# Issuing striped scores in fours, with whole units of products between them

## The chip, the cores and the metric

The kernel runs on one core of a Trainium2 chip. The metric is the device time of one execution in microseconds. The engines have short names in the profile: PE is TensorE (PEld its weight loads), DVE is VectorE, ACT is ScalarE, POOL is GpSimd, SP is SyncE.

## The reference, cut to what matters

The whole is one layer of three blocks: a cross attention of 512 queries to 8192 context rows, a self attention with a tanh gate, and a quantised feed-forward block, each added to x. The change lies in the cross attention alone:

```
q = x @ Wq.T + bq                      # x is layer-normed first
k = context @ Wk.T + bk                # context: (2, 8192, 384)
v = context @ Wv.T + bv
attn = jnp.einsum('bihd,bjhd->bhij', q, k) * SCALE     # 16 heads of 32
attn = jax.nn.softmax(attn, axis=-1)
out = jnp.einsum('bhij,bjhd->bihd', attn, v)
```

The kernel does it in two passes over the context. Pass 1 (`project_context`) makes keys and values, stores them, and finds the row maxima of approximate scores, from which the softmax's shifts come. Pass 2 (`attend`) loads keys and values again and does the softmax and the product. Only pass 1 is touched.

## The kernel before, in words

Pass 1 walks over 32 chunks of 512 context rows, 16 of each of the two batches (`every_chunk`: a loop of two chunks a turn, and the last two written out). In a chunk, TensorE has two kinds of work.

Products (`products`, L404 and L410) make the keys and values of the next chunk: eight units of nine matmuls of 128 rows by 512 columns. Units alternate between keys (to `p_ps[0]`) and values (to `p_ps[1]`), and the nine matmuls of a unit accumulate in one PSUM bank. ScalarE evacuates a finished unit (L356 keys, L360 values), and VectorE makes the keys' low part (`low_keys`, L462). A key unit's first product waits until the low part of the one before is done, a value unit's until the evacuation of the one before is.

Scores (`scores`, L430) are 32 units a chunk, of two matmuls each. A matmul uses 32 rows of the array, one head, so the four matmuls of two following units lie in four different stripes of rows. A unit fills two PSUM banks, one of three slots `s_ps[SLOTS[n]]`. It first waits until the unit that had the slot before has been read:

```
SLOTS = [(n + 2) % 3 for n in range(NS)]
tenant = max(k for k in range(-NS, n) if SLOTS[k % NS] == SLOTS[n])
```

Within a chunk this tenant is the unit three before. Who reads a unit is set by `BY_ACT`: of each eight units, numbers 0, 2, 4, 6 and 7 are copied to SBUF by ScalarE as bf16 (`copy_scores`, L368) and numbers 1, 3 and 5 are reduced to their maximum by VectorE (`reduce_scores`, L468). VectorE also merges two copies at a time into a running maximum (`merge`, L477), ten merges a chunk; a copy into one of the two buffers waits for the merge that last read it. ScalarE makes the high part of a later chunk's context once per chunk (`high_part`, L110), GpSimd the low part (L118), SyncE stores keys and values and loads context.

The order of the work on each engine is written out by hand, in 16 cycles `y` per chunk. A cycle is two score units; every second one is followed by an evacuation on ScalarE, and every fourth by a low part on VectorE. After the 16th chunk VectorE folds the batch's running maxima (`fold`, L495 to L508) and starts afresh. The last chunk has no next one, so it has no products. The waits are counters that each engine's instructions raise, and each engine works through its own list in order.

Of the kernel before, what the change touches and what calls it, by code (L numbers as in the profile page):

```python
# [230 lines left out]
def project_context(nc, ident, context, bkT, kh_d, kl_d, v_d, shift_h_d, shift_l_d):  # L231
# [7 lines left out]
    with ExitStack() as ctx:  # L239
# [3 lines left out]
        CYCLES = NS // 2  # L243
# [33 lines left out]
        NPROD = 2 * G * KC * len(PASSES)  # L277
# [4 lines left out]
        def by_act(n):  # L282

            return sum(BY_ACT[:n % NS]) + n // NS * NA

        def every_chunk(eng, b, body, peeled, first=0):


            for cb in range(first):
                body((b * NCH + cb) // 2, cb % 2, None, cb)  # L290
            with eng.Fori(first // 2, (NCH - peeled) // 2) as i:
                for s in range(2):
                    body(i + b * (NCH // 2), s, None, None)
            for cb in range(NCH - peeled, NCH):
                body((b * NCH + cb) // 2, cb % 2, (B - b) * NCH - cb - 1, cb)

        def exists(left, ahead):

            return left is None or left >= ahead

        with nc.Block() as block:
            @block.sync
            def _(sp):
                sp.dma_start(bk[:, :], bkT).then_inc(bk_loaded, 16)
                kh_v, kl_v, v_v = (a.rearrange("(b g c) p n -> b c p g n", g=G, c=NCH) for a in (kh_d, kl_d, v_d))

                for s in range(2):
                    context.load(sp, 2 + s, s)
                for b in range(B):
                    def chunk(i, s, left, cb):  # L310
                        c = i * 2 + s

                        sp.wait_ge(kl_done, (c + 1) * G + KL_CREDIT)
                        sp.dma_start(kh_v[b, c - b * NCH], kh[:, s, :, :].bitcast(F32)).then_inc(k_stored[s], 16)
                        sp.dma_start(kl_v[b, c - b * NCH], kl[:, s, :, :].bitcast(F32)).then_inc(k_stored[s], 16)
                        sp.wait_ge(v_copied, (c + 1) * TPC + V_CREDIT)
                        sp.dma_start(v_v[b, c - b * NCH], vs[:, s, :, :, :].rearrange("p g t d -> p g (t d)")).then_inc(v_stored[s], 16)
                        if exists(left, 4):
                            sp.wait_ge(low_split, (c + 3) * KC)
                            context.load(sp, c + 4, s)  # L320

                    every_chunk(sp, b, chunk, 4)
                for part, to, done in ((shift_h, shift_h_d, split_h), (shift_l, shift_l_d, split_l)):
                    sp.wait_ge(done, 1)
                    sp.dma_start(to.rearrange("b r q -> (b r) q"), part[:, :].bitcast(F32)).then_inc(shift_stored, 16)
                sp.wait_ge(shift_stored, 32)
                for s in range(2):
                    sp.wait_ge(k_stored[s], B * NCH // 2 * 32)
                    sp.wait_ge(v_stored[s], B * NCH // 2 * 16)
# [61 lines left out]
            @block.tensor  # L391
            def _(pe):
                def products(c, s, n):

                    u, r = divmod(n, UNIT)
                    k, (wp, cp) = r // len(PASSES), PASSES[r % len(PASSES)]
                    if n == 0:
                        pe.wait_ge(low_split, (c + 1) * KC)
                    t = u // 2
                    first, final = r == 0, r == UNIT - 1  # L400
                    if u % 2 == 0:
                        if first:
                            pe.wait_ge(kl_done, c * G + (t + KL_CREDIT))
                        last = pe.matmul(p_ps[0][:, :], wk[wp][:, k, t * P:(t + 1) * P], cxp[cp][:, s, k, :],  # L404
                                         start=first, stop=final)
                        done = k_done
                    else:
                        if first:
                            pe.wait_ge(v_copied, c * TPC + (t + V_CREDIT))
                        last = pe.matmul(p_ps[1][:, :], cxp[cp][:, s, k, t * P:(t + 1) * P], wv[wp][:, k, :],  # L410
                                         start=first, stop=final)
                        done = v_done
                    if final:
                        last.then_inc(done, 1)

                def scores(c, s, b, n):

                    r, pair = divmod(n, PAIRS)
                    g, q = divmod(r, TPS)
                    if n == 0:  # L420
                        pe.wait_ge(k_copied, (c + 1) * G)

                    tenant = max(k for k in range(-NS, n) if SLOTS[k % NS] == SLOTS[n])
                    if BY_ACT[tenant % NS]:
                        pe.wait_ge(s_copied, c * NA + (by_act(tenant + 1) + COPY_CREDIT))
                    else:
                        pe.wait_ge(s_reduced, c * ND + (tenant + 1 - by_act(tenant + 1) + REDUCE_CREDIT))
                    for e in range(2):
                        rows = slice((pair * 2 + e) * HD, (pair * 2 + e + 1) * HD)
                        last = pe.matmul(s_ps[SLOTS[n]][:, e, :], qh[rows, b * G + g, q * P:(q + 1) * P],  # L430
                                         kh[rows, s, g, :], start=True, stop=True)
                    last.then_inc(s_done, 1)

                for n in range(NPROD):
                    products(0, 0, n)
                for b in range(B):
                    def chunk(i, s, left, cb):
                        c = i * 2 + s
                        for y in range(CYCLES):
                            scores(c, s, b, 2 * y)  # L440
                            scores(c, s, b, 2 * y + 1)
                            if exists(left, 1):
                                for k in range(y * NPROD // CYCLES, (y + 1) * NPROD // CYCLES):
                                    products(c + 1, 1 - s, k)

                    every_chunk(pe, b, chunk, 2)

                pe.wait_ge(mx_turned, B)
                pe.transpose(s_ps[0][:, 0, 0:P], mx_rows[:, :], ident[:, :]).then_inc(row_done, 1)
# [1244 lines left out]
```

## Time and profile before

| what | value |
|---|---|
| median of 3 runs | 2789.31 us (2788.49 to 2789.78) |
| the profiled execution | 2784.93 us |
| its span, first to last instruction | 2783.1 us |
| mean granted TensorE clock | 0.952 |
| TensorE matmul busy | 2503.6 us (90%), x12550 |
| TensorE weight loads busy | 1197.3 us (43%) |
| VectorE busy | 2249.1 us (81%) |
| ScalarE busy | 2067.9 us (74%) |
| GpSimd busy | 164.0 us (6%) |

Busy time is from one execution on the profiler. Matmuls overlap one another in the array, so the busy time of TensorE counts a stretch as busy from the first start to the last end; what a matmul costs is read better from the starts of those that follow each other. On VectorE and ScalarE, too, an instruction may start a little before the recorded end of the one ahead of it. Numbers of a row in the timeline are the start, the length up to the end of the last of the merged instructions, and how many were merged.

### The profile page before, as it was taken

To read this page: it belongs to the slowest core of one execution; us is meant where nothing else is said; L and a number is where in the kernel's file an instruction comes from. 1 tells how busy PE (TensorE), PEld (TensorE's weight loads), DVE (VectorE), ACT (ScalarE), POOL (GpSimd) and SP (SyncE) were. 2 spreads that over 40 slices of the span, in tenths; PEclk is the share of its full clock that TensorE was granted. 3 is DMA by queue.
4 is the path that set the end of the run, shared out by engine and by line. 5 is a ranking of instruction groups with operands and counts; after the bars stand their busy time and mean duration, and the time that the engine had idled before them with its cause. 6 is when DMAs were issued, how large, how long until landed. Compare 5 with 4: busy or idle time off the path is not lost. (4 is left out here: it accounts for less than half of the span.)

```text
span 2783.1 us, 40356 instructions
## 1 busy us (share of the span) xinstructions
PE 2503.6 (90%) x12550; PEld 1197.3 (43%) x12553; DVE 2249.1 (81%) x1721; ACT 2067.9 (74%) x2263; POOL 164.0 (6%) x143
## 2 busy tenths in 40 slices
PE   6999999989999985999999999999999965769595
PEld 3555555545555542333333333333333323622272
DVE  3799999989999996879898989888999966250386
ACT  2788888868888874878887888888888842446176
POOL 1111111111111100000000000000000011000100
PEclk9999999989999987999999999999999987989788
DMA  4343343333333324464545545455544431065000
GB/s 174 124 149 113 127 156 113 125 113 139 132 118 138 129 91 106 115 178 117 126 120 121 121 117 128 117 121 121 132 118 116 121 132 46 1 197 105 20 1 31
DMA packets 156577, 317.83 MB, mean 114 GB/s; under 512 B 15440, under 2 KB 15696, under 8 KB 154960
## 3 DMA queue, kind: packets, MB, share of 16 engines
q1 hardware_dynamic: 155984, 312.85, 39.1%
q0 software_dynamic: 528, 4.19, 0.4%
q8 instruction: 31, 0.51, 0.1%
q14 instruction: 34, 0.28, 0.0%
HBM read 199.42 MB, written 117.57 MB: 114 GB/s over the span
## 5 line engine op out<-in xcount | busy, mean ns | idle before, releaser
L780 ACT ACTIVATE a_pr<-a_sps 128x1024 f32<-128x1024 f32 x1024 | 993.4, 1023 | 195.4 <-PE a_sps L683 178.0
L820 DVE TENSOR_TENSOR a_total<-a_pr,a_total 128x2048 f32<-128x2048 f32 x440 | 1008.6, 2292 | 112.4 <-ACT a_pr L780 77.2
L368 ACT ACTIVATE c_copied<-c_sps 128x1024 bf16<-128x1024 f32 x640 | 628.1, 1024 | 177.3 <-PE c_sps L430 119.2
L683 PE MATMUL a_sps<-a_qs,a_ks 98*128 98x512 f32 x2048 | 619.2, 424 | 29.3 <-DMA a_ks<-keys_low 19.7
L683 PEld LDWEIGHTS a_sps<-a_qs,a_ks 98*128 98x128 f32 x2048 | 348.1, 190 | 506.6 <-ACT a_pr L780 437.5
L696 PE MATMUL a_ops<-a_pr,a_v 128*32 128x512 f32 x4096 | 548.7, 608 | 0.3 <-ACT a_pr L780 0.3
L468 DVE TENSOR_REDUCE c_direct<-c_sps 128x2 f32<-128x1024 f32 x384 | 465.9, 1220 | 63.8 <-PE c_sps L430 63.3
L430 PE MATMUL c_sps<-c_kh,context_qh 32*128 32x512 f32 x2048 | 332.5, 503 | 40.6 <-ACT c_copied L368 18.4
L477 DVE TENSOR_TENSOR c_top<-c_copied,c_top 128x2048 bf16<-128x2048 bf16 x300 | 365.0, 1217 | 3.8 <-ACT c_copied L368 0.9
L404 PE MATMUL c_pps<-context_parts,context_wk 128*128 128x512 f32 x1152 | 336.9, 420 | 14.1 <-DVE c_kl L462 8.0
L410 PE MATMUL c_pps<-context_wv,context_parts 128*128 128x512 f32 x1152 | 336.8, 420 | 0.0
L430 PEld LDWEIGHTS c_sps<-c_kh,context_qh 32*128 32x128 f32 x2048 | 130.2, 185 | 268.4 <-issue 138.1
L404 PEld LDWEIGHTS c_pps<-context_parts,context_wk 128*128 128x128 f32 x1152 | 198.6, 189 | 106.4 <-issue 52.9
L410 PEld LDWEIGHTS c_pps<-context_wv,context_parts 128*128 128x128 f32 x1152 | 198.9, 190 | 89.8 <-issue 60.4
L118 POOL TENSOR_TENSOR context_parts<-context_cx,context_parts 128x512 fp32r<-128x512 f32 x90 | 115.5, 1283 | 818.6 <-DVE c_top L477 732.7
L696 PEld LDWEIGHTS a_ops<-a_pr,a_v 128*32 128x32 f32 x4096 | 80.9, 108 | 190.6 <-issue 189.1
L462 DVE SCALAR_TENSOR_TENSOR c_kl<-c_pps,c_bk,c_kh 128x512 fp32r<-128x512 f32 x128 | 95.4, 745 | 19.9 <-ACT c_kh L356 19.9
L1365 ACT ACTIVATE r_res<-r_s,r_bias 128x1024 f32<-128x1024 f32 x64 | 71.0, 1113 | 46.3 <-PE r_s L1334 46.3
L356 ACT ACTIVATE c_kh<-c_pps,c_bk 128x512 fp32r<-128x512 f32 x128 | 87.6, 684 | 13.4 <-PE c_pps L404 13.4
L1381 DVE TENSOR_TENSOR self_fT<-r_o,self_gT 128x512 f32<-128x512 f32 x8 | 5.5, 691 | 103.9 <-PE r_o L1353 103.9
L360 ACT ACTIVATE c_vs<-c_pps 128x512 f32<-128x512 f32 x128 | 77.4, 605 | 4.7 <-PE c_pps L410 4.7
L1086 PE MATMUL s_pps<-s_wh,s_xT 128*128 128x512 f32 x192 | 62.7, 409 | 9.4 <-DVE s_xT L1058 9.4
(193 smaller groups left out, 1391.3 us busy)
## 6 DMA issues: line engine op xcount, KB each, us to landing
a_ks<-keys_high SPq DMA_DIRECT2D x256, 256.0 KB, 3.8
keys_high<-c_kh SPq DMA_DIRECT2D x32, 1024.0 KB, 4.5
keys_low<-c_kl SPq DMA_DIRECT2D x32, 1024.0 KB, 6.7
values<-c_vs SPq DMA_DIRECT2D x32, 1024.0 KB, 8.5
a_ks<-keys_low SPq DMA_DIRECT2D x128, 256.0 KB, 4.6
a_v<-values SPq DMA_DIRECT2D x128, 256.0 KB, 2.7
context_cx<-in_context SPq DMA_DIRECT2D x32, 768.0 KB, 4.4
a_qs<-queries_high SPq DMA_DIRECT2D x16, 256.0 KB
```

The lines of the kernel that those rows point to most:

```text
L118: pool.tensor_tensor(self.parts[1][:, s, k, :], self.cx[:, s, k, :], self.parts[0][:, s, k, :].bitcast(F32), ALU.subtract).then_inc(self.l ...
L368: act.activation(copied[:, a // 2 % 2, a % 2, :], s_ps[SLOTS[n]][:, :, :].rearrange("p e k -> p (e k)"), ACT.Copy).then_inc(s_copied, 1)
L404: last = pe.matmul(p_ps[0][:, :], wk[wp][:, k, t * P:(t + 1) * P], cxp[cp][:, s, k, :], start=first, stop=final)
L410: last = pe.matmul(p_ps[1][:, :], cxp[cp][:, s, k, t * P:(t + 1) * P], wv[wp][:, k, :], start=first, stop=final)
L430: last = pe.matmul(s_ps[SLOTS[n]][:, e, :], qh[rows, b * G + g, q * P:(q + 1) * P], kh[rows, s, g, :], start=True, stop=True)
L462: dve.scalar_tensor_tensor(out=kl[:, s, u, :], in0=p_ps[0][:, :], scalar=bk[:, u:u + 1], in1=kh[:, s, u, :].bitcast(F32), op0=ALU.add, op1 ...
L468: dve.tensor_reduce(direct[:, s, d, :], s_ps[SLOTS[n]][:, :, :], AX.X, ALU.max).then_inc(s_reduced, 1)
L477: dve.tensor_tensor(to, unit, to, ALU.max).then_inc(merged, 1)
L683: last = pe.matmul(s_ps[SLOTS[u]][:, e, :], ks[:, s, j, t * P:(t + 1) * P], qs[:, r, j, :], start=True, stop=True)
L696: last = pe.matmul(o_ps[rows, :], v[:, s, t, rows], pr[:, u % NP, e, :], start=opens, stop=False, skip_group_check=True)
L780: act.activation(pr[:, u % NP, :, :], s_ps[SLOTS[u]][:, :, :], ACT.Exp).then_inc(exp_done, 1)
L820: dve.tensor_tensor(to, unit, to, ALU.add).then_inc(summed, 2)
```

## The change

Before, TensorE issued in each of the 16 cycles of a chunk two score units and then four or five products. Now it goes through the cycles two at a time: four score units, and then the nine products of one whole unit. The matmuls, their operands, their waits and their counters stay as they were, and so do the lists of the other engines.

```
--- before.py
+++ after.py
@@ -436,11 +436,11 @@
                 for b in range(B):
                     def chunk(i, s, left, cb):
                         c = i * 2 + s
-                        for y in range(CYCLES):
-                            scores(c, s, b, 2 * y)
-                            scores(c, s, b, 2 * y + 1)
+                        for y in range(0, CYCLES, 2):
+                            for n in range(2 * y, 2 * y + 4):
+                                scores(c, s, b, n)
                             if exists(left, 1):
-                                for k in range(y * NPROD // CYCLES, (y + 1) * NPROD // CYCLES):
+                                for k in range(y * NPROD // CYCLES, (y + 2) * NPROD // CYCLES):
                                     products(c + 1, 1 - s, k)
 
                     every_chunk(pe, b, chunk, 2)
```

## Rows read from the trace of the kernel before

**Rows 1.** Windows: stretch, its length, busy us (instructions) by engine, clock, DMA share, GB/s

```profile
300.00:500.00 200.00, 193.57 (x910) 108.44 (x908) 187.81 (x181) 166.01 (x194) 26.94 (x21) 1.00 0.35 127
```

**Rows 2.** Waits, 300 to 900 us: who waited for whom, total, times, longest

```profile
PEld c_sps L430 <- ACT c_copied L368: 63.0, 149, 0.6
DVE c_direct L468 <- PE c_sps L430: 38.3, 77, 3.4
```

**Rows 3.** Timeline (start, length, engine, line, operation, count, idle before): chunk 0 and 31 begin

```profile
77.52 0.51 PE L430 MATMUL c_sps<-c_kh,context_qh 32*128 32x512 f32 x4
...
1018.88 0.49 PE L430 MATMUL c_sps<-c_kh,context_qh 32*128 32x512 f32 x2
```

**Rows 4.** Timeline, a stretch in the middle of pass 1

```profile
326.59 1.98 ACT L368 ACTIVATE c_copied<-c_sps 128x1024 bf16<-128x1024 f32 x2 [0.92 <-DVE c_top L477]
...
327.61 1.22 DVE L477 TENSOR_TENSOR c_top<-c_copied,c_top 128x2048 bf16<-128x2048 bf16 x1
...
327.67 0.50 PE L430 MATMUL c_sps<-c_kh,context_qh 32*128 32x512 f32 x2 [0.15 <-ACT c_copied L368]
...
328.10 1.20 PE L410 MATMUL c_pps<-context_wv,context_parts 128*128 128x512 f32 x4
...
328.74 1.22 DVE L468 TENSOR_REDUCE c_direct<-c_sps 128x2 f32<-128x1024 f32 x1
...
329.23 0.50 PE L430 MATMUL c_sps<-c_kh,context_qh 32*128 32x512 f32 x4
...
329.66 1.43 PE L410 MATMUL c_pps<-context_wv,context_parts 128*128 128x512 f32 x5
329.85 2.86 ACT L368 ACTIVATE c_copied<-c_sps 128x1024 bf16<-128x1024 f32 x3 [0.69 <-PE c_sps L430]
...
331.01 0.75 DVE L462 SCALAR_TENSOR_TENSOR c_kl<-c_pps,c_bk,c_kh 128x512 fp32r<-128x512 f32 x1
...
331.02 0.50 PE L430 MATMUL c_sps<-c_kh,context_qh 32*128 32x512 f32 x4
```

**Rows 5.** Timeline, scores and the copy that waited for them

```profile
347.94 0.51 PE L430 MATMUL c_sps<-c_kh,context_qh 32*128 32x512 f32 x4
...
348.49 1.02 ACT L368 ACTIVATE c_copied<-c_sps 128x1024 bf16<-128x1024 f32 x1 [0.73 <-PE c_sps L430]
```

**Rows 6.** Timeline, TensorE before the first chunk: whole units of products

```profile
65.18 2.21 PE L404 MATMUL c_pps<-context_parts,context_wk 128*128 128x512 f32 x9
67.23 2.20 PE L410 MATMUL c_pps<-context_wv,context_parts 128*128 128x512 f32 x9
```

**Rows 7.** Timeline, ScalarE's kinds of work one after the other

```profile
319.40 1.48 ACT L110 ACTIVATE context_parts<-context_cx 128x1536 fp32r<-128x1536 f32 x1
...
320.78 1.01 ACT L368 ACTIVATE c_copied<-c_sps 128x1024 bf16<-128x1024 f32 x1
...
321.68 0.69 ACT L356 ACTIVATE c_kh<-c_pps,c_bk 128x512 fp32r<-128x512 f32 x1
...
322.25 2.94 ACT L368 ACTIVATE c_copied<-c_sps 128x1024 bf16<-128x1024 f32 x3
```

**Rows 8.** Timeline, after VectorE has folded the first batch

```profile
571.95 0.88 PE L430 MATMUL c_sps<-c_kh,context_qh 32*128 32x512 f32 x4 [12.11 <-DVE c_direct L468]
...
572.76 2.08 PE L410 MATMUL c_pps<-context_wv,context_parts 128*128 128x512 f32 x4
...
574.77 0.80 PE L430 MATMUL c_sps<-c_kh,context_qh 32*128 32x512 f32 x4
...
575.50 2.50 PE L410 MATMUL c_pps<-context_wv,context_parts 128*128 128x512 f32 x5
575.60 1.94 ACT L368 ACTIVATE c_copied<-c_sps 128x1024 bf16<-128x1024 f32 x2 [1.14 <-PE c_sps L430]
...
577.93 0.80 PE L430 MATMUL c_sps<-c_kh,context_qh 32*128 32x512 f32 x4
```

**Rows 9.** Windows, a stretch of the last chunk, which has no products

```profile
1025.00:1030.00 5.00, 3.02 (x14) 1.28 (x12) 4.44 (x5) 3.60 (x5) 0.00 (x0) 0.50 0.79 293
```

## The prediction

> **What bounds the kernel now.** I read the page's slices first (pass 1 fills them from about 78 to 1019 us, TensorE's granted clock at full but for two dips), then a window of its middle, then who waits for whom, and last the order of single instructions. In the window [rows 1] TensorE is recorded busy for 193.6 of 200 us, VectorE for 187.8 and ScalarE for 166.0, at clock 1.00: three engines close to their limits, none at it. The waits [rows 2] tie them together: in 600 us TensorE's weight loads for scores wait 63.0 us for ScalarE's copies, in 149 places of at most 0.6 us, and VectorE's maxima wait 38.3 us for scores. So what sets the end is a ring: scores fill a PSUM slot, ScalarE or VectorE empties it, and the scores three units later may then use it.
>
> The ring's pace comes from the first scores of chunk 0 and of chunk 31 [rows 3]: 1018.88 - 77.52 = 941.4 us for 31 chunks that carry products. Of this 12.1 us are the one wait while VectorE folds the first batch [rows 8], so a chunk takes (941.4 - 12.1) / 31 = 30.0 us. One chunk is 32 score units and 72 products; I count in quads of four units and nine products, eight to a chunk: 3.75 us a quad.
>
> VectorE's own work in a chunk is 12 maxima and 10 merges at 1.13 us from start to start (327.61 to 328.74), 4 low parts of 0.75 us [rows 4] and a small merge, about 0.1: 22 x 1.13 + 4 x 0.75 + 0.1 = 28.0 us, or 3.50 us a quad.
>
> **The change, part by part.** No instruction is added or removed. Each chunk keeps 64 score matmuls and 72 products, and no queue but TensorE's is reordered; SP's transfers and POOL's splits follow the same counters as before.
>
> *What it removes.* Half the changes between striped scores and full-array products. In [rows 4] a score burst takes 0.43 us until the products behind it start (327.67 to 328.10), and five products 1.36 us until the next scores (329.66 to 331.02). A product alone costs (67.23 - 65.18) / 9 = 0.228 us [rows 6], so the way back to scores costs 1.36 - 5 x 0.228 = 0.22 us. Two units side by side stream one product's time at the least, 0.21 to 0.23 us, so the way out costs about 0.2 us too. One pair of changes fewer per quad saves TensorE 0.2 + 0.22 = about 0.4 us; its quad without waits falls from 2 x 0.43 + 9 x 0.228 + 2 x 0.22 = 3.35 us to about 2.9 us.
>
> *What it adds.* There are three slots. The fourth unit of a quad goes into the slot of the first, in every quad, the first of a chunk included (SLOTS gives units 0 and 3 the same number). The first unit is always an even one, so ScalarE empties it. Before, the first two units were issued and four or five products then ran while ScalarE copied; now nothing stands between the first unit and the fourth, and the nine products are queued behind the fourth's wait. Follow one quad from the start of its first scores, at 0:
>
> - ScalarE, idle, starts the copy 0.55 us after scores begin (347.94 to 348.49) [rows 5].
> - TensorE's waiting scores start 1.08 us after that copy starts (326.59 to 327.67, where the wait on the copy is named) [rows 4]. The fourth unit thus starts at 1.63 us.
> - The products start 0.43 us later, at 2.06 us.
> - Nine products and the way back take 9 x 0.228 + 0.22 = 2.27 us. The next quad starts at 4.33 us.
>
> The next quad can't begin earlier by any other way, since TensorE's queue holds these in this order. That is 4.33 us against 3.75, and the saved 0.4 us is already in it.
>
> *Whether something else is later still.* ScalarE must be free 0.55 us into each quad. Start to start a copy takes 0.90 to 0.98 us, a key evacuation 0.57, the high part 1.38 [rows 7]. Its fullest quad is the first of a chunk: copy at 0.55, value evacuation, copy, high part, done by 0.55 + 2 x 0.95 + 0.57 + 1.38 = 4.40 us, and it is next needed at 4.33 + 0.55 = 4.88: 0.48 us to spare. With two copies at the end of an odd quad, the last ends near 4.04 us, before the next quad's third unit asks for its slot. VectorE's fullest quad holds two maxima and two merges, 4 x 1.13 = 4.52 us from 0.55 on: the next starts 0.2 us late and catches up with its lighter load; no unit that TensorE waits for as the fourth is VectorE's. A copy's wait for the merge that frees its buffer is met in time; in a few quads it moves the second copy from 2.0 to 3.0 us, which still ends before 4.88. If this cover were gone, a half microsecond a chunk would cost 31 x 0.5 = 15 us.
>
> *The folding stretch.* Folding lasts as long as before and TensorE waits for it in the same way; I keep its 12.1 us on both sides (by the walk 9 to 15). Chunk 31 has no products, and its order of scores is unchanged.
>
> *Sum.* 8 x 4.33 = 34.6 us a chunk, against 30.0: 4.6 x 31 = 143 us. The profiled execution took 2784.9 us (1.8 us around its span), so 2928; the median of the runs shown is 4.4 us above it, which gives 2932.
>
> *Bounds.* The added wait has no longer row of its own kind in the steady stretch: 0.6 us is the longest there [rows 2]. Its lower end is therefore 0 us of loss, with TensorE's saving kept; the upper end is the walk with ScalarE's start at 0.62 us (329.23 to 329.85) [rows 4] and the lost cover, 248 x 0.07 + 15 = 32 us more. I take the walk, as each of its terms has a row. On the other side the terms may be short by 0.03 us each, 248 x 0.08 = 20 us less. Own range: 2912 to 2964.
>
> A rule bears on the removed part. The rows show about 0.2 us lost at each change of shape [rows 4, 6]. The Trainium skill, page "TensorEngine Tiling (Array Packing)", section "Key Properties", says that a change of tiling mode drains TensorE, which speaks for the change; the trace agrees with the 0.22 us on the way back. By that rule alone the sum would be a gain, the first rival below. The same page's section "PSUM Bottleneck" warns that tiling quickens TensorE and not the emptying of PSUM, which is the side that the walk takes.
>
> **The rivals.**
> *Faster.* TensorE's lost changes are what holds the ring, and the fourth unit's wait is swallowed because ScalarE finishes the first copy while TensorE is still on units two and three. Place: the fourth scores of each quad. Then VectorE becomes the bound at 28.0 us a chunk: 2.0 x 31 = 62 us less, 2727. For it: VectorE waits 38.3 us in 600 for scores [rows 2]. Against it: units two and three keep TensorE for some 0.5 us, and the copy ends 1.63 us after the quad begins. It decides from the point where the fourth scores start less than 1.63 - (4.33 - 3.75) = 1.05 us into the quad: below that a quad is shorter than before, down to VectorE's 3.50 us.
> *No change.* The products get by the waiting scores, so that TensorE does not stand, and the quad stays at 3.75 us: 2789. Against it: in [rows 4] the products behind the second pair of a waiting burst start only after it (327.67, then 328.10).
> *Much slower through the clock.* In chunk 31, where TensorE issues scores alone and stands between bursts, the granted clock reads 0.50 [rows 9], the 1.2 GHz level; it is low as well after the 12.1 us wait [rows 8]. At that level five products and the way back take 2.43 us and four 2.01, scores hold the products 0.73 us, and ScalarE starts 0.83 us after scores [rows 8]: a quad is 0.83 + 1.08 + 0.73 + (2.43 + 4 x 0.42) = 6.75 us. Always low, that is 248 x 2.42 = 600 us above my forecast, 3532; half the time, 3232. For it: the change makes TensorE stand some 0.9 us in every quad. Against it: nine products at a stretch follow each stand, and the clock of the same engine stayed at 1.00 through waits of 0.6 us in the steady stretch [rows 1, 2].
>
> **How the numbers follow.** Forecast 0.82, faster 0.05, no change 0.03, clock 0.08, and 0.02 for a smaller loss by a mixture. So faster 0.05, same 0.03 (within 0.2%, about what a measurement of this kernel can tell from no change), slower 0.92. The likeliest case is 2932. Since the terms are read from single rows, I widen its own range to 2885 to 2995; that leaves out the faster and the unchanged case, the clock case and a little of the forecast's own tails, under 2 in 10.
>
> **What would show it.** First scores of successive chunks 34.6 us apart; in each quad about 0.9 us of TensorE idle before the fourth scores, named as a wait for ScalarE's copy, some 230 us in all; VectorE's busy share in the middle of the pass down from 0.94 to near 0.81; clock 1.00. I am wrong if that wait is short or named for VectorE, if chunks come at 30 us or less, or if the middle of the pass shows a granted clock under 1.00.

## The result, and the profile after

The changed kernel takes 2943.3 us (median of 4), the kernel before 2788.9 us: a ratio of 1.0545, 95% interval 1.0509 to 1.0582. The forecast was 2932 us. Executions of the changed kernel differ more than those of before: they took 2934.5, 2937.3, 2949.3 (the profiled one) and 3000.8 us, the last at a mean clock of 0.924, where the others had 0.949 to 0.956, and it counts in the median but not in the ratio.

The window that stood in [rows 1], of the kernel after (stretch, its length, busy us and instructions by engine, clock, DMA share, GB/s):

```profile
300.00:500.00 200.00, 157.73 (x783) 96.23 (x782) 163.09 (x156) 144.02 (x167) 23.28 (x18) 1.00 0.30 109
```

All three engines are less busy, TensorE 157.7 us against 193.6 and VectorE 163.1 against 187.8, at the same full clock. Nothing became slower; something waits. The waits of 300 to 900 us, as in [rows 2], say who (who waited for whom, total us, times, longest):

```profile
PEld c_sps L430 <- ACT c_copied L368: 183.0, 145, 1.5
ACT c_copied L368 <- PE c_sps L430: 159.0, 132, 11.7
DVE c_direct L468 <- PE c_sps L430: 120.9, 86, 4.4
PE c_sps L430 <- ACT c_copied L368: 118.6, 131, 1.0
```

The last of these lines in the same window of the kernel before, and in the kernel after for the whole of the 31 chunks (78 to 1184 us):

```profile
PE c_sps L430 <- ACT c_copied L368: 8.6, 35, 0.3
...
PE c_sps L430 <- ACT c_copied L368: 224.9, 247, 1.0
```

TensorE's score matmuls themselves now wait 118.6 us for ScalarE's copies, 8.6 before, and its weight loads 183.0 us, 63.0 before. VectorE waits 120.9 us for scores, 38.3 before. ScalarE and TensorE wait for each other: that is a ring of two engines. The order of instructions shows one turn of it, and the first scores of the next chunk (start, length, engine, line, operation, count, idle before):

```profile
356.56 0.74 PE L430 MATMUL c_sps<-c_kh,context_qh 32*128 32x512 f32 x6
...
357.18 1.02 ACT L368 ACTIVATE c_copied<-c_sps 128x1024 bf16<-128x1024 f32 x1 [0.97 <-PE c_sps L430]
...
358.26 0.50 PE L430 MATMUL c_sps<-c_kh,context_qh 32*128 32x512 f32 x2 [0.96 <-ACT c_copied L368]
...
358.69 2.33 PE L404 MATMUL c_pps<-context_parts,context_wk 128*128 128x512 f32 x9
...
360.95 0.73 PE L430 MATMUL c_sps<-c_kh,context_qh 32*128 32x512 f32 x6
...
391.36 0.74 PE L430 MATMUL c_sps<-c_kh,context_qh 32*128 32x512 f32 x6
```

Three units are issued at once (six matmuls), ScalarE starts the first one's copy 0.62 us later, the fourth unit starts 1.08 us after that and has waited 0.96 us, its products follow after 0.43 us, and nine products and the way back take 2.26 us: 4.39 us. Other quads take 4.30 to 4.32 us, where ScalarE starts after 0.54 us. The chunk is 391.36 - 356.56 = 34.80 us.

A second thing happens after VectorE has folded the first batch, where [rows 8] stood (the same columns):

```profile
649.72 0.88 PE L430 MATMUL c_sps<-c_kh,context_qh 32*128 32x512 f32 x4 [10.78 <-DVE c_direct L468]
...
656.57 1.22 PE L430 MATMUL c_sps<-c_kh,context_qh 32*128 32x512 f32 x6
...
659.21 4.21 PE L404 MATMUL c_pps<-context_parts,context_wk 128*128 128x512 f32 x9
...
690.60 1.22 PE L430 MATMUL c_sps<-c_kh,context_qh 32*128 32x512 f32 x6
...
693.23 3.54 PE L410 MATMUL c_pps<-context_wv,context_parts 128*128 128x512 f32 x9
696.70 0.73 PE L430 MATMUL c_sps<-c_kh,context_qh 32*128 32x512 f32 x6
```

Nine products take 4.21 us there and 2.33 us elsewhere. The granted clock reads 0.50, the 1.2 GHz level, from 642 to 694 us: it fell while TensorE still stood. The quads have their full pace again from 696.70. Seven quads took 696.70 - 649.72 = 47.0 us, where seven at 4.35 us are 30.5: 16.5 us lost. The kernel before was back at full clock between 7 and 8 us after its wait.

The whole adds up. From the first scores of chunk 0 (78.15) to those of chunk 31 (1183.67) it is 1105.5 us, 164 more than the 941.4 of [rows 3]: 31 x 34.80 = 1078.8 for the chunks, 10.8 for the wait at the fold, 16.5 for the lower clock, together 1106.1.

### The profile page after: what moved, and what is told of

It reads as the page before. It is cut to its first block and busy times, and to the rows that moved or that the text cites. A ratio compares the mean times of both kernels' runs of the same rounds, so it can differ in the third digit from the quotient of the medians.

```text
span 2947.5 us, 40359 instructions
## 1 busy us (share of the span) xinstructions
PE 2471.7 (84%) x12553; PEld 1220.6 (41%) x12553; DVE 2254.8 (76%) x1721; ACT 2072.2 (70%) x2263; POOL 164.8 (6%) x143
## 5 line engine op out<-in xcount | busy, mean ns | idle before, releaser
L368 ACT ACTIVATE c_copied<-c_sps 128x1024 bf16<-128x1024 f32 x640 | 642.1, 1027 | 338.2 <-PE c_sps L430 280.9
L404 PE MATMUL c_pps<-context_parts,context_wk 128*128 128x512 f32 x1152 | 306.0, 411 | 6.5 <-DVEq L455 6.5
L410 PE MATMUL c_pps<-context_wv,context_parts 128*128 128x512 f32 x1152 | 306.2, 411 | 0.0
L404 PEld LDWEIGHTS c_pps<-context_parts,context_wk 128*128 128x128 f32 x1152 | 211.4, 192 | 78.5 <-issue 38.3
L410 PEld LDWEIGHTS c_pps<-context_wv,context_parts 128*128 128x128 f32 x1152 | 211.8, 192 | 72.1 <-issue 31.3
```

The source lines that it names most:

```text
L368: act.activation(copied[:, a // 2 % 2, a % 2, :], s_ps[SLOTS[n]][:, :, :].rearrange("p e k -> p (e k)"), ACT.Copy).then_inc(s_copied, 1)
```

## The experiments

The theory: a quad is the ring of a burst's first copy and its fourth unit. The rivals: that it is the length of the bursts and of the products' runs as such; that changes of shape cost nothing; and for the lower clock after the fold, that it was a chance or hangs on something else.

### Bursts of three

```
issued = 0
for size in [3] * 10 + [2]:
    for n in range(issued, issued + size):
        scores(c, s, b, n)
    if exists(left, 1):
        for k in range(issued * NPROD // NS, (issued + size) * NPROD // NS):
            products(c + 1, 1 - s, k)
    issued += size
```

> The order of before with bursts of three score units, the last burst of two, and 6.75 products on average behind each (4.5 behind the last). Theory (the wait of a burst's fourth unit for the copy of its first): three units never meet a slot of their own burst, so that wait is gone, while TensorE changes shape 11 times a chunk and not 16 as in before. TensorE's burst is then 0.43 + 0.21 + 6.55 x 0.228 + 0.22 = 2.35 us, 25.9 a chunk, and VectorE's 28.0 us a chunk bound it: 28.0 to 29.5 us a chunk, 2727 to 2775 us. Rival (longer bursts and longer runs of products starve ScalarE and VectorE, so that time grows with the size of the burst): three lies half way between two and four, about 32.4 us a chunk, 2860 us.

2818.5 us, ratio 1.0113 (1.0096 to 1.0130). Both missed: the theory said faster, the rival 2860. A stretch of its timeline:

```profile
334.77 1.94 ACT L368 ACTIVATE c_copied<-c_sps 128x1024 bf16<-128x1024 f32 x2 [1.64 <-DVE c_top L479]
334.91 0.50 PE L430 MATMUL c_sps<-c_kh,context_qh 32*128 32x512 f32 x2
...
335.84 0.59 PE L430 MATMUL c_sps<-c_kh,context_qh 32*128 32x512 f32 x4 [0.44 <-ACT c_copied L368]
...
346.53 1.94 ACT L368 ACTIVATE c_copied<-c_sps 128x1024 bf16<-128x1024 f32 x2 [1.33 <-DVE c_top L479]
...
347.61 0.49 PE L430 MATMUL c_sps<-c_kh,context_qh 32*128 32x512 f32 x2 [1.02 <-ACT c_copied L368]
```

The wait for copies is still there, inside bursts that were to be free of it: the slot's former unit, now of the burst ahead, is late, because ScalarE itself stood 1.64 or 1.33 us for a merge of VectorE. From 300 to 900 us ScalarE waits 60.3 us for merges, 34.3 before. So a burst that fits the slots takes away most of the loss, and what is left goes with VectorE's list, which is written for cycles of two units. No run changed that list under bursts of three, so that it is the list is argued from these waits and not shown. I had bounded that kernel by VectorE's sum of work, as if its order were free.

### Four products ahead of the fourth unit

```
for size in [3, 1] * (NS // 4):     # scores, then 4 or 5 products
```

> As the changed kernel, but four of the nine products of a quad stand ahead of its fourth score unit, and five behind it. Theory: the four products (0.43 + 4 x 0.228 + 0.22 us) cover the copy of the first unit, so the wait before the fourth unit falls from 0.9 us to under 0.2 us; the quad is TensorE's 3.56 us or somewhat more, 28.5 to 30.5 us a chunk, 2740 to 2800 us, though TensorE changes shape as often as in before. Rival (it is the unequal sizes of the bursts, three and one, that leave VectorE and ScalarE without work): the quad stays above 4 us, 2860 us or more.

2787.95 us, ratio 1.0000 (0.9991 to 1.0010). All the loss is gone, with the same four units and nine products per quad. The starts of four quads:

```profile
340.49 0.74 PE L430 MATMUL c_sps<-c_kh,context_qh 32*128 32x512 f32 x6
...
344.06 1.06 PE L430 MATMUL c_sps<-c_kh,context_qh 32*128 32x512 f32 x6
...
347.99 0.73 PE L430 MATMUL c_sps<-c_kh,context_qh 32*128 32x512 f32 x6
...
351.60 1.08 PE L430 MATMUL c_sps<-c_kh,context_qh 32*128 32x512 f32 x6
```

Quads take 3.57, 3.93 and 3.61 us in turn: the shorter are TensorE's own 3.56 us, and in the longer the third unit starts late (1.06 us for the burst, not 0.74), for a slot that VectorE still reads: 4.6 us of waits for its maxima in 200 us. So with the copy covered the loss is gone. As this run also has bursts of three and one in place of four, it takes the next one, which keeps the bursts of four, to tell the copy from the size of the bursts.

### A shorter first copy, in the new order and in the old

```
width = CH if n % 4 == 0 else 2 * CH
act.activation(copied[:, a // 2 % 2, a % 2, 0:width], ..., ACT.Copy)
```

> The changed kernel with the copy of the first unit of each quad cut to 512 of its 1024 columns (the maxima of that unit's second head are left out). Evacuations of 512 columns take about 0.43 us less than a copy of 1024. Theory: the wait hangs on just this copy, so each quad falls by 0.43 us, 34.8 to 31.4 us a chunk, 248 x 0.43 = 107 us in all: about 2835 us. Rival (the pace is set by the length of the products' run, or by VectorE): ScalarE is idle for long stretches anyway, and the time changes by under 20 us, 2920 us or more.

In this run and its control VectorE also clears the copies' buffer once, ahead of the pass.

2831.8 us (2830.3 to 2832.3), 3 us from the theory's figure.

```profile
336.17 0.73 PE L432 MATMUL c_sps<-c_kh,context_qh 32*128 32x512 f32 x6
336.71 0.60 ACT L369 ACTIVATE c_copied<-c_sps 128x512 bf16<-128x512 f32 x1 [0.50 <-PE c_sps L432]
...
337.36 0.50 PE L432 MATMUL c_sps<-c_kh,context_qh 32*128 32x512 f32 x2 [0.45 <-ACT c_copied L369]
...
340.04 0.76 PE L432 MATMUL c_sps<-c_kh,context_qh 32*128 32x512 f32 x6
```

The copy takes 0.60 us, TensorE's wait falls to 0.45 us, and this quad to 3.87 us. A chunk takes 31.4 us (320.49 to 351.86), as expected, though bursts and runs of products have the lengths of the changed kernel: the copy of the first unit, and not the size of the bursts, sets the pace.

> The kernel before with the same cut of ScalarE's copies to 512 columns as the cut run of the changed kernel (each fourth unit; the maxima of its second head are left out). It is the control for that run. Theory: in the old order this copy is hidden behind the products, and VectorE's 28.0 us a chunk bound what can be won: 0 to 60 us less, 2730 to 2789 us, not 107. Rival (ScalarE's time counts as such in either order): the same 107 us less, 2682 us.

2772.7 us, ratio 0.9940 (0.9926 to 0.9954): 16 us won, not 107. By the shortest executions the cut is worth 104 us in the new order (2934.5 to 2830.3), more than six times as much, because there it lies on the ring.

### Bursts of one: the price of a change of shape

```
for size in [1] * NS:     # 2 or 3 products behind each unit
```

> The order of before with bursts of one score unit and two or three products behind each, so that TensorE changes shape 32 times a chunk and not 16. It prices the change of shape by itself. From the rows of before (0.43 us from scores to products, 0.22 us back, 0.228 a product): a quad is 4 x 0.65 + 9 x 0.228 = 4.65 us, 37.2 us a chunk, 3012 us. Rival (changes of shape are hidden behind VectorE's and ScalarE's work, since no engine is full): 30 us a chunk, 2789 us.

3393.6 us, ratio 1.217. Two quads of the first batch, and the windows ahead of the fold and behind it:

```profile
332.30 0.50 PE L430 MATMUL c_sps<-c_kh,context_qh 32*128 32x512 f32 x2
...
341.52 0.50 PE L430 MATMUL c_sps<-c_kh,context_qh 32*128 32x512 f32 x2
```

```profile
300.00:500.00 200.00, 200.00 (x739) 91.71 (x739) 154.00 (x147) 141.87 (x159) 19.08 (x15) 1.00 0.31 114
...
800.00:1000.00 200.00, 200.00 (x431) 87.52 (x429) 90.58 (x86) 83.53 (x93) 11.50 (x9) 0.50 0.20 73
```

In the first batch a quad takes 9.22 / 2 = 4.61 us, against 4.65 expected: the price of a change of shape is right, and TensorE alone is the bound. Behind the fold the clock reads 0.50 in every window down to 1600 us; a quad of 17 matmuls then takes 200 x 17 / 431 = 7.9 us, and 15 chunks of it cost 15 x 8 x 3.29 = 395 us more; the excess over the expected 3012 us is 382. The clock is low there while TensorE is recorded busy for all of the 200 us. I had thought that TensorE's standing in each quad keeps it low; here it stays low without any wait between the recorded matmuls. The record counts a change of shape as busy, so it does not say how full the array was.

### The new order in one batch only

```
for size in ([4] * (NS // 4) if b == 0 else [2] * (NS // 2)):     # b == 1 in the second run
```

> The new order in the 16 chunks of the first batch alone, the old order in those of the second. Theory (the fourth unit's wait costs 4.8 us a chunk wherever the new order runs, and after VectorE's fold the clock stays at its lower level for some 46 us only because TensorE then stands in every quad): 16 x 4.8 = 77 us more than before, 2866 us; after the fold the old order is running, so the lower level lasts under 10 us as in before, and executions agree within about 5 us. Rival (the long stretch at the lower level was a chance of that one execution, or comes from what ran ahead of the fold): no difference to the next kernel but for one chunk's 4.8 us, and the same spread.

2862.9 us (2861.8 to 2865.1): 74 us more than before, 4.7 us for each of 16 chunks.

> The new order in the chunks of the second batch alone, the old order in the first. Theory: 15 x 4.8 = 72 us for the wait and 10 to 40 us for the stretch at the lower clock after the fold, which ends at a different time in each execution: 2870 to 2900 us, spread 10 us or more between executions, the granted clock after the fold at 0.50 for 20 us or more. Rival (chance, or what ran ahead): 2861 us, executions within 5 us, lower level for under 10 us.

2859.7 us (2859.0 to 2861.1): 71 us, 4.7 us for each of 15 chunks, and, by the times, no long stretch at the lower clock in any execution. The loss goes with the chunks that have the new order and adds up. On the clock the theory missed and the rival's figures held: the new order runs behind this fold, and in the profile the clock was back within the first nine products.

### The clock after the fold

> The changed kernel once more, for its spread. Theory: the time is 2932 us plus what the stretch at the lower clock after the fold costs in that execution, so executions differ by 10 us or more and the longer ones show the lower mean clock; the profile shows that stretch longer than the 8 us of before. Rival (the 46 us of the first profile were a chance): executions agree within 5 us near 2935 us, and the stretch is under 10 us.

2937.1, 2937.3, 2940.4, 2950.1, 2960.1 and 2980.1 us, with mean clocks of 0.953, 0.952, 0.951, 0.947, 0.942 and 0.934: the longer, the lower the clock. The profile is of the one at 2950.1 and has the same seven slow quads, 650.29 to 697.28 us. The first profile was no single chance. That the other long executions lost their time in the same place is argued from their clocks. The execution of 3000.8 us fits too: at 16.5 us lost in 47.0, its 64 us more than 2937 would be some 180 us at half clock, which takes 0.03 off the mean, and its mean is 0.924; this is an estimate from times and clocks alone.

Two more runs changed what stands around the fold:

```
# first: behind the fold (b == 1, chunks 0 and 1 of the batch); second: ahead of it (b == 0, the last two)
for size in ([2] * (NS // 2) if <these two chunks> else [4] * (NS // 4)):
```

> The changed kernel, with the old order in the first two chunks after VectorE's fold. Theory (the lower clock after the fold lasts where quads of four and nine follow it, from one quad to many): with the old order there the clock is back at full within 10 us in every execution, as in before; 2935 - 2 x 4.8 = 2925 us with executions within 6 us of each other. Rival (it hangs on what ran ahead of the fold, or on nothing in the order): executions still differ by 10 us and more.

> The changed kernel, with the old order in the last two chunks ahead of VectorE's fold, and the new one from the fold on, which is what stands around the fold in the run with the new order in the second batch alone (five executions within 2 us). Rival of the run above (what runs ahead of the fold decides): executions within 5 us of each other near 2925 us. Theory of the run above (the order after the fold decides, and those five agreed by chance): executions differ by 10 us or more, the shortest near 2925 us.

2924.8 us (2923.0 to 2928.5) and 2927.9 us (2926.0 to 2928.7). Neither shows a long stretch, so the old order on either side of the fold was enough to be without it in five executions each. The new order behind the fold with the old one ahead of it, here and in the run with the second batch alone, makes ten executions, within 3 us of each other in each run: the order behind the fold brought the long stretch by itself in none of them. In the profile of the second the clock came back within the first run of products, 4.15 us long, though quads of four and nine follow the fold as in the changed kernel:

```profile
638.95 0.88 PE L430 MATMUL c_sps<-c_kh,context_qh 32*128 32x512 f32 x4 [11.77 <-DVE c_direct L470]
...
641.66 4.15 PE L410 MATMUL c_pps<-context_wv,context_parts 128*128 128x512 f32 x9
645.74 0.73 PE L430 MATMUL c_sps<-c_kh,context_qh 32*128 32x512 f32 x6
```

What decides whether the clock rises in the first quad or much later is open. The runs show that it can stay at the lower level for 47 us in the changed kernel and for the rest of the pass with bursts of one.

### Merges ahead of maxima, in the old order and in the new

```
 for y in range(CYCLES):
+    while 2 * ready + 2 <= by_act(2 * y):
+        merge(c, ready, cb == 0)
+        ready += 1
     for n in (2 * y, 2 * y + 1):
         if not BY_ACT[n]:
             reduce_scores(c, s, n)
-    while 2 * ready + 2 <= by_act(2 * y):
-        merge(c, ready, cb == 0)
-        ready += 1
```

> The kernel before, with VectorE's merges of a cycle put ahead of its maxima in its list. The changed kernel's quad is a ring through TensorE and ScalarE; the old order's 30.0 us a chunk is set elsewhere, with VectorE's work at 28.0 us and waits of ScalarE's copies for merges (34.3 us in 600) and of VectorE for scores (38.3 us). Theory: merges that are ready go first, ScalarE gets its buffers sooner, VectorE fills its gaps, and a chunk falls to 28.3 to 29 us, 31 to 53 us less: 2735 to 2757 us. Rival (VectorE is not what holds the old order; the maxima come later and hold TensorE's slots longer): 2789 us or more.

2747.4 us, ratio 0.9856 (0.9841 to 0.9871): faster than both kernels. Its window and one of its waits:

```profile
300.00:500.00 200.00, 196.98 (x948) 111.36 (x946) 196.27 (x188) 174.75 (x203) 26.70 (x21) 1.00 0.38 138
```

```profile
DVE c_direct L468 <- PE c_sps L430: 2.5, 5, 1.1
```

VectorE is busy 196.3 of 200 us, ScalarE's waits for merges no longer appear in the list of 300 to 900 us, and VectorE's waits for scores fall from 38.3 to 2.5 us. A chunk falls from 30.0 to 28.7 us. So the old order was held by the order of VectorE's own list, and the new pace lies 0.7 us a chunk above the 28.0 us that I took for VectorE's floor.

> The changed kernel with the same edit of VectorE's list. Theory: VectorE has 34.8 - 28.0 = 6.8 us a chunk to spare and does not stand in the ring, so the pace does not change, 34.8 us a chunk, and the shortest execution stays within 3 us of 2935 us. Rival (VectorE's merges hold ScalarE's copies in the new order too): 20 us less or more.

2937.4 us (2933.5 to 2939.9), ratio 1.0534 (1.0519 to 1.0548): the shortest is 1 us from the shortest of the changed kernel. From 300 to 500 us TensorE is busy for 157.73 us, to the digit as without the edit. The edit that wins 40 us in the old order wins nothing in the new one, since VectorE does not stand in that ring. These five executions have the new order on both sides of the fold and, by their times, no long stretch at the lower clock either.

## Why the prediction was right, and where it was off

- *The wait of the fourth unit.* Right in place, cause and size. The steps of the walk measured 0.54 or 0.62, 1.08, 0.43 and 2.26 us; forecast were 0.55, 1.08, 0.43 and 2.27. The wait is named for ScalarE's copy and lasts 0.88 to 0.96 us, 224.9 us in 247 places where some 230 us were forecast, and VectorE's busy share fell to 0.815, where 0.81 was. The covered order (2788 us) and the cut copy (2832 us, its control 2773) show that it is this wait.
- *The sum of a chunk.* 34.80 us against 34.6. The term that was short is ScalarE's start after the scores: I took the smaller of the two values that the rows showed, and half of the quads have the larger. That is 31 x 0.16 = 5 us; with the rounding to 4.6 us a chunk, the 143 us of the sum were 149.5.
- *What TensorE saves.* A change of shape costs what the rows gave, as the bursts of one show (4.61 us a quad, 4.65 expected). It was in the sum, and the wait takes more than it gives. The rival that counted only this saving fell, since TensorE's free time was not what the ring lacked. The Trainium skill, page "TensorEngine Tiling (Array Packing)", section "Key Properties", says that a change of tiling mode drains TensorE; the trace agrees, with the 4.61 us a quad of the bursts of one.
- *Cover by ScalarE and VectorE.* It held: ScalarE was free at the head of each quad, and VectorE's list did not matter (merges first changed nothing in the new order). The second copy that waits for a merge starts 2.97 us into its quad (330.54 to 333.51), where 3.0 was forecast.
- *What bounds the kernel before.* I called it a ring of scores and readers through the slots. Merges first shows that the order of VectorE's list held some 1.3 of the 2.0 us between 30.0 and VectorE's 28.0. The sum used the measured 30.0 us, so nothing of the forecast hung on this.
- *The folding stretch.* This step failed. I kept its 12.1 us on both sides; the wait itself was 10.8 us, but behind it the lower clock took 16.5 us in the profiled execution, and in others, by their times, between next to nothing and some 45 us (2935 to 2980 us) or, if the longest belongs here, some 65 (3000.8). I had the clock as a rival for the whole pass, with TensorE's standing in each quad as its ground. It came at the fold alone: the middle of the pass, with a wait of some 0.9 us in every quad, stayed at 1.00, so the ground was wrong. That the forecast is within 3 us of the shortest execution is partly luck: the chunks were 6.5 us short, and 4.4 us added for the median of before made up most of that.
- *The rivals.* Faster by 62 us: the fourth scores would have had to start within 1.05 us, and started at 1.61 to 1.70. No change: no products passed the waiting scores. The clock for the whole pass: 1.00 in its middle. One ground against it was misread: the waits of 0.6 us in [rows 2] are those of weight loads, and the matmuls stood at most 0.3 us. The clock stayed at 1.00 through waits of 0.96 us all the same. The rival's price of a quad at the lower level was good, 6.75 us against 6.77 to 6.86 in the full slow quads behind the fold.

## What to carry to other kernels

Count the units that an engine issues in one go against the buffers that they fill: with three slots, the fourth unit of a burst waits for the first one's reader in full, and whatever is queued behind it waits too. Work that has to be done anyway belongs between the two, and how often the engine changes shape mattered here only with bursts of one, where TensorE was the bound. Before a list is regrouped to save an engine's time, see which engine's own order holds the pace: here it was VectorE's, and two of its loops exchanged won 1.4%.

## What the runs showed of the hardware that I had not expected

During a wait of 10.8 to 13.0 us at the fold TensorE's granted clock fell to the lower level in all 14 profiles. How long it stayed there once TensorE worked again differed widely: between 7 and 8 us in the kernel before, one quad or seven (47 us) with quads of four units and nine products, and with bursts of one to the end of the pass, 900 us at 0.50 (700 to 1600 us) with TensorE recorded busy throughout. Executions of the changed kernel differed by up to 66 us, the longer ones at the lower mean clock. TensorE's busy share does not show it: in the profile of the changed kernel it is 0.79 from 300 to 500 us at a clock of 1.00, and 0.90 from 650 to 695 us at 0.50.
